# Constants made ahead of the pairs, and the second norm's odd tile with its variance on ScalarE and its row on VectorE

## The chip, the cores and the metric

The kernel runs on one core of one Trainium2 chip. A core has five engines that run their own instruction streams and meet at semaphores: TensorE (PE in the profile, with its weight loads as PEld), VectorE (DVE), ScalarE (ACT), GpSimd (POOL) and SyncE (SP, which issues DMAs). The metric is the device time of one execution in microseconds, lower is better; given is the median of three runs.

## What is computed

A cross attention block and a mixture of experts, each behind a layer norm without weights, and each added to its input. `x` is 4 x 1024 x 256, the context 4 x 64 x 192, and there are 8 experts with a hidden size of 1024.

```python
x = x + xattn(layernorm(x), ctx_768, Wq, bq, Wk, bk, Wv, bv)     # 64 keys per batch, one head of 256
x = x + ffn(layernorm(x), Wg, W1, b1, W2, b2)

def ffn(x, ...):                       # x: 4096 tokens of 256
    gates = softmax(xf @ Wg.T)         # 8 experts
    topw, topi = top_k(gates, 2)
    C = round(2 * T * 1.05 / 8)        # slots of one expert; later tokens are dropped
    ... # tokens go to the slots of their experts in order of choice and token
    h = gelu(buf @ W1 + b1); y = h @ W2 + b2
    out = sum over the two choices of topw * y[slot]
```

## The kernel before

**The tiles.** The 4096 tokens make 32 tiles of 128, taken in 16 pairs of two tiles, t = 0 and t = 1. A first part goes through the pairs (attention, second norm, gates) and, between them, routes the tokens in four chunks of eight tiles. A second part then runs the experts: 24 units of three tiles, gathered by slot, with float32 products split into a high and a low part, so that TensorE makes three matmuls for one.

**The pairs.** `step1(s)` stands in each engine's stream and is run for s = 0 to 21 (`STEPS`). It works on several pairs at once, each at another stage: in step s TensorE transposes pair s and makes the scores of pair s-1, ScalarE takes the sum of squares of pair s-1 (L610) and the exponentials of pair s-2 (L620), VectorE scales the scores of pair s-2 (L928) and takes their maximum (L941), and TensorE makes the attended values of pair s-3 (L1211). VectorE adds these to `x` as `x1` of pair s-4 (L911, one instruction for each tile). GpSimd turns the sums of squares of pair s-1 into `rstd1` with two small instructions (L462, L464).

**The second norm.** For pair s-4, VectorE takes bn_stats (L936) and bn_aggr (L956) of both tiles. GpSimd makes `var2`, `nmean2`, `rstd2` and `shift2` of the pair from them (L470 to L475), and then the normalised row of tile 0 (L480). The row of tile 1 is made by ScalarE one step later, for pair s-5 (L627). The rows hold 256 values and 8 gate logits, which come out of the value matrix of the attention (`ROW` is 264). A further column of the scores' matrix already gives the negative mean of `x`, scaled, in column `ROW` of `x_sb` (`XW` is 265). Before the change it is used in the first norm alone.

**The routing.** Every second step from 7 on, VectorE takes the gates of a batch of four tiles (gmax, gsub, gsum, ginv, rows). For chunk c, it chooses the two experts in step 10 + 4c (L816 to L829), finds the slots two steps later (L837 to L841, which wait for TensorE's placing, L1241), and makes one-hot matrices in that step and the next (L852 to L859). The last chunk follows after the steps. From there a chain on VectorE and TensorE leads to `slot_token` (L1018) and to the first gather.

**Constants and weights.** GpSimd makes the constants of the routing in nine parts, `routing_constants(0)` to `(8)`, one at the head of each of its steps 0 to 8. ScalarE makes `iota_slot` in steps 4 and 5 (L630) and the high parts of the first expert's weights in steps 8 to 15 (L562, L566).

**What sets the order.** Each engine runs its instructions in the order of the code, and an instruction that waits for a semaphore holds all behind it. `keep_warm` (L1173) are products of zeros on TensorE that fill its gaps in steps 4 to 15.

Of the kernel before, what the change touches and what calls it, by code (L numbers as in the profile page):

```python
# [20 lines left out]
P = 128  # L21
# [4 lines left out]
ALU = mybir.AluOpType  # L26
# [14 lines left out]
def xattn_moe(nc, x, ctx, Wq, bq, Wk, bk, Wv, bv, Wg, W1, b1, W2, b2, out):  # L41
# [22 lines left out]
    XW = ROW + 1  # L64
    XR = 8
# [13 lines left out]
    with ExitStack() as stack:  # L79
# [55 lines left out]
        wv_sb = tmp("wv_sb", [P, 2, ROW])  # L135
# [7 lines left out]
        bv_sb = tmp("bv_sb", [P, ROW])  # L143
# [7 lines left out]
        v_sb = tmp("v_sb", [P, B, 2, ROW])  # L151
# [3 lines left out]
        wgT = tmp("wgT", [P, KD, E])  # L155
# [4 lines left out]
        ssq = tmp("ssq", [P, 2, 2])  # L160
        var1 = tmp("var1", [P, 2, 2])
# [7 lines left out]
        x1 = tmp("x1", [P, X1, 2, ROW])  # L169
# [65 lines left out]
        xg_copied = sem("xg_copied")  # L235
        ssq_made, var1_made, rstd1_made = sem("ssq_made"), sem("var1_made"), sem("rstd1_made")
# [13 lines left out]
        mean_col_made = sem("mean_col_made")  # L250
        same_choice_made = sem("same_choice_made")
# [148 lines left out]
        def _(pool):  # L400
# [17 lines left out]
            const(pool.memset(gathered[:], 0.0))  # L418
# [33 lines left out]

            def step1(s):
                if s < 9:
                    routing_constants(s)
# [9 lines left out]
                if due(s, 4):  # L465
                    p = s - 4
                    r = p % 2
                    pool.wait_ge(mv2_made, p + 1)
                    pool.wait_ge(rows1_made, p)
                    pool.tensor_scalar(var2[:, r], mv2[:, r, :, 1], 1.0, EPS, ALU.mult, ALU.add)  # L470
                    pool.tensor_scalar(nmean2[:, r], mv2[:, r, :, 0], -1.0, 0.0, ALU.mult, ALU.add).then_inc(var2_made, 1)
# [8 lines left out]
                    pool.tensor_scalar(rows[:, p % RR, 0], x1[:, p % X1, 0], rstd2[:, r, 0:1], shift2[:, r, 0:1], ALU.mult, ALU.add).then_inc(rows0_made, 1)  # L480
# [22 lines left out]
            for ring in range(X1):  # L503
                pool.wait_ge(x1_stored[ring], 16 * (PAIRS // X1 + 1))
            pool.wait_ge(slots_ready, 1)
# [35 lines left out]
        def _(act):  # L541

            act.sem_inc(rows1_made, 1)
# [42 lines left out]
            def step1(s):  # L586
# [41 lines left out]
                if 4 <= s < 4 + TOP_K:  # L628
                    act.wait_ge(routing_consts, 4)
                    act.activation(iota_slot[:, s - 4], iota_odd[:], ACT.Copy, scale=(0.5 / P, -0.5 / P)[s - 4]).then_inc(iota_scaled, 1)  # L630
# [7 lines left out]
                if 8 <= s < 16:  # L638
                    if s == 8:
                        act.wait_ge(w1_in, 16)  # L640
                    if s == 12:
                        act.wait_ge(w2_in, 16)
                    (w1_high, w2_high)[s // 4 - 2](0, 0, s % 4)
# [75 lines left out]
        def _(dve):  # L719

            for begun in (y_summed, y_ready):
                dve.sem_inc(begun, UT)

# [6 lines left out]
            dve.memset(wv_sb[CR:P, 1, :], 0.0).then_inc(padded, 1)  # L730
            dve.memset(zeros_bf[:], 0.0).then_inc(zeroed, 1)

# [25 lines left out]
            dve.tensor_copy(wgT[:], g_ps.rearrange("p (k e) -> p k e", k=KD)).then_inc(small_copied, 1)  # L758
# [17 lines left out]
            def value_gates():  # L776

                dve.wait_ge(prep_pe, 10)
                dve.wait_ge(wv_in, 48)
                dve.tensor_copy(wv_sb[:, :, D:ROW], bank[4][:, 0:2 * E].rearrange("p (n e) -> p n e", n=2)).then_inc(vg_copied, 1)  # L780
                dve.tensor_copy(bv_sb[:, D:ROW], bank[4][:, 2 * E:3 * E]).then_inc(vg_copied, 1)

            def values(two):
# [4 lines left out]
                for b in (2 * two, 2 * two + 1):  # L788
                    made = slice(b % 2 * KEYS, (b % 2 + 1) * KEYS)
                    for t in range(2):  # L790
                        dve.tensor_tensor(v_sb[t * KEYS:(t + 1) * KEYS, b, t], bank[5 + 2 * two][made, 0:ROW], bv_sb[made], ALU.add).then_inc(values_made, 1)
# [106 lines left out]
            def step1(s):  # L898
                if due(s, 4):
# [10 lines left out]
                    for t in range(2):  # L910
                        ins = dve.scalar_tensor_tensor(out=x1[:, p % X1, t], in0=ps_att[t][:, 0:ROW], scalar=pinv[:, r, t:t + 1],  # L911
                                                       in1=x_sb[:, p % XR, t, 0:ROW], op0=ALU.mult, op1=ALU.add)
                    ins.then_inc(x1_made, 1)
                if due(s, 3):
# [16 lines left out]
                if due(s, 4):  # L931
# [18 lines left out]
                if due(s, 4):  # L950
# [146 lines left out]
        def _(pe):  # L1097
# [51 lines left out]
            def value_gates():  # L1149

                pe.wait_ge(wvT_copied, 1)
                pe.wait_ge(bv_wide_made, KD)
                for c in range(2):
                    for h in range(KD):
                        pe.matmul(bank[4][:, c * E:(c + 1) * E], wvT[:, h, c * P:(c + 1) * P], wgT[:, h, :], start=(h == 0), stop=(h == KD - 1))
# [222 lines left out]
```

## Time and profile before

| | us |
|---|---|
| median of three runs (548.79 to 549.38) | 548.81 |
| the profiled execution | 549.23 |
| its span, from the first to the last instruction | 547.5 |

Where the span goes, by stage (busy us of each engine, and TensorE's mean granted clock as a share of full speed):

| stage, us | what runs | PE | DVE | ACT | POOL | clock |
|---|---|---|---|---|---|---|
| 0 to 12.30 | loads, weights turned and folded | 6.72 | 6.67 | 2.56 | 8.21 | 1.00 |
| 12.30 to 30.59 | steps 0 to 5 | 16.67 | 11.66 | 12.81 | 10.10 | 1.00 |
| 30.59 to 45.48 | steps 6 to 9 | 14.27 | 10.60 | 13.83 | 12.62 | 1.00 |
| 45.48 to 92.00 | steps 10 to 20 with the routing | 36.42 | 39.54 | 32.45 | 29.67 | 0.86 |
| 92.00 to 116.00 | end of the routing, first gather | 19.02 | 16.30 | 5.72 | 5.91 | 0.62 |
| 116.00 to 547.50 | experts | 414.50 | 236.78 | 182.83 | 197.90 | 0.98 |

A row of the timeline gives the start and the duration of an instruction, its engine and line, what it writes and reads, and in brackets how long its engine sat idle before it and what ended that. The two instructions of a line that are merged into one row (x2) start one after the other; the duration is that of both. The next instruction of an engine can start a little before the one ahead has ended.

### The profile page before, as it was taken

The numbers are of one execution on the slowest core, as the hardware profiler recorded it, in microseconds if no ns is written. First come the engines' busy times: TensorE is split into PE (matmuls) and PEld (weight loads), VectorE is DVE, ScalarE is ACT, GpSimd is POOL, SyncE is SP. The second block draws the span as 40 slices with busy tenths as digits, with TensorE's granted clock in tenths as the row PEclk, the third lists the DMA queues.
The fourth block names the chain that finished last, engine by engine and source line by source line (L and its number), as shares of the span: only waits on it lengthen the run. The fifth ranks groups of instructions, "written<-read, shape, count | busy, mean of one in ns | idle before, by whom it ended". The sixth has DMA issues, their size and how long they took to land. (4 is left out here: it accounts for less than half of the span.)

```text
span 547.5 us, 11270 instructions
## 1 busy us (share of the span) xinstructions
PE 507.6 (93%) x3577; PEld 479.9 (88%) x3577; DVE 321.6 (59%) x910; ACT 250.2 (46%) x597; POOL 264.4 (48%) x309
## 2 busy tenths in 40 slices
PE   5998875999999999999999999999999999999970
PEld 4877653599999999999999999999999999999970
DVE  5578978846565575556556546664666546554330
ACT  2788954234453454445444534443454344443320
POOL 5588644070364535554544644545446355542332
PEclk9999985599999999999999999999999999999995
DMA  7745333143444245233432452345244323231221
GB/s 212 239 141 185 123 135 121 40 127 132 116 83 95 38 117 136 45 53 106 125 62 33 117 133 43 79 90 124 48 116 105 69 38 50 50 49 19 30 24 19
DMA packets 41777, 50.18 MB, mean 92 GB/s; under 512 B 6167, under 2 KB 37495, under 8 KB 41743
## 3 DMA queue, kind: packets, MB, share of 16 engines
q0 software_dynamic: 14944, 18.05, 19.7%
q1 hardware_dynamic: 25439, 31.18, 17.4%
q10 hardware_dynamic: 1360, 0.53, 0.4%
q8 instruction: 17, 0.28, 0.2%
q14 instruction: 17, 0.14, 0.1%
HBM read 32.14 MB, written 17.59 MB: 91 GB/s over the span
## 5 line engine op out<-in xcount | busy, mean ns | idle before, releaser
L532 POOL DMA_INDIRECT out_dram<-y_out,unit_token x72 | 119.3, 1657 | 197.8 <-DMA out_dram<-y_out,unit_token 98.5
L669 ACT ACTIVATE h_f<-bank,b1T 128x384 f32<-128x384 f32 (+1 forms) x192 | 107.1, 559 | 187.2 <-PE bank L1300 185.9
L1037 DVE CAST h_hi<-h_f 128x384 fp32r<-128x384 f32 (+1 forms) x192 | 72.3, 377 | 165.8 <-ACT h_f L669 163.8
L1317 PE MATMUL bank<-w_hi,h_hi 128*128 128x256 f32 (+1 forms) x576 | 164.2, 285 | 0.0
L1319 PE MATMUL bank<-w_hi,h_lo 128*128 128x256 f32 (+1 forms) x576 | 162.3, 282 | 0.0
L1318 PE MATMUL bank<-w_lo,h_hi 128*128 128x256 f32 (+1 forms) x576 | 162.1, 281 | 0.0
L1296 PE MATMUL bank<-in_hi,w_hi 128*128 128x384 f32 (+1 forms) x384 | 125.4, 327 | 0.1
L1300 PE MATMUL bank<-in_lo,w_hi 128*128 128x384 f32 (+1 forms) x384 | 125.3, 326 | 0.0
L1297 PE MATMUL bank<-in_hi,w_lo 128*128 128x384 f32 (+1 forms) x384 | 125.2, 326 | 0.0
L1318 PEld LDWEIGHTS bank<-w_lo,h_hi 128*128 128x128 f32 (+1 forms) x576 | 104.6, 182 | 0.7
L1317 PEld LDWEIGHTS bank<-w_hi,h_hi 128*128 128x128 f32 (+1 forms) x576 | 104.4, 181 | 0.5
L1319 PEld LDWEIGHTS bank<-w_hi,h_lo 128*128 128x128 f32 (+1 forms) x576 | 104.8, 182 | 0.0
L1042 DVE TENSOR_TENSOR h_lo<-h_f,h_hi 128x384 fp32r<-128x384 f32 (+1 forms) x192 | 99.8, 524 | 0.0
L495 POOL DMA_INDIRECT gathered<-rows_scratch,unit_token x63 | 67.9, 1077 | 29.6 <-POOL unit_token L487 16.8
L1296 PEld LDWEIGHTS bank<-in_hi,w_hi 128*128 128x128 f32 x384 | 72.4, 189 | 0.4 <-issue 0.4
L1297 PEld LDWEIGHTS bank<-in_hi,w_lo 128*128 128x128 f32 x384 | 72.3, 188 | 0.0
L1300 PEld LDWEIGHTS bank<-in_lo,w_hi 128*128 128x128 f32 x384 | 72.1, 188 | 0.2 <-DVE in_lo L1028 0.2
L682 ACT ACTIVATE y_out<-y_sum,gate_of 128x256 f32<-128x256 f32 (+1 forms) x72 | 36.5, 507 | 45.6 <-DVE y_sum L1051 37.5
L1051 DVE TENSOR_TENSOR y_sum<-bank,b_wide 128x256 f32<-128x256 f32 (+1 forms) x72 | 29.9, 415 | 12.4 <-PE bank L1319 12.4
L1211 PE MATMUL bank<-v_sb,pT 128*128 128x264 f32 x64 | 20.3, 444 | 10.1 <-issue 6.7
L1028 DVE TENSOR_TENSOR in_lo<-bank,in_hi 128x384 fp32r<-128x384 f32 (+1 forms) x48 | 23.0, 519 | 5.5 <-ACT in_hi L660 5.5
L1211 PEld LDWEIGHTS bank<-v_sb,pT 128*128 128x128 f32 x64 | 11.8, 206 | 14.6 <-ACT pT L592 6.6
(162 smaller groups left out, 553.7 us busy)
## 6 DMA issues: line engine op xcount, KB each, us to landing
w_raw<-in_L_ffn_W_dram SPq DMA_DIRECT2D x16, 1024.0 KB, 5.3
rows_scratch<-rows SPq DMA_DIRECT2D x8, 528.0 KB
out_dram<-x SPq DMA_DIRECT2D x16, 256.0 KB
x_sb<-in_x_dram SPq DMA_DIRECT2D x15, 256.0 KB, 3.5
out_dram<-y_out,unit_token POOLq DMA_INDIRECT x72, 3.9
b_wide<-in_L_ffn_b_dram SPq DMA_DIRECT2D x8, 128.0 KB, 3.2
gathered<-rows_scratch,unit_token POOLq DMA_INDIRECT x63, 3.0
wq_sb<-in_L_xattn_Wq_dram ACTq DMA_DIRECT2D x1, 256.0 KB, 3.8
```

The costliest lines, as they stand in the source:

```text
L495: pool.indirect_dma_start(gathered[0:n_rows, ring, j, :], None, rows_dram[:, :], bass.IndirectOffsetOnAxis(ap=unit_token[0:n_rows, index, ...
L532: pool.indirect_dma_start(out[:, :], bass.IndirectOffsetOnAxis(ap=unit_token[0:n_rows, u, j:j + 1], axis=0), y_out[0:n_rows, j, :], None, ...
L669: act.activation(h_f32[:, chunk % 3, 0:N], ps_up[chunk % 3][:, 0:N], ACT.Gelu, bias=cols(b1T, HC * e + c, 1)).then_inc(gelu_made, 1)
L682: act.activation(y_out[0:m, j], y_sum[0:m, j], ACT.Copy, scale=gate_of[0:m, u % 3, j:j + 1]).then_inc(y_ready, 1)
L1037: dve.tensor_copy(h_hi[u % 2][:, c, 0:N], h_f32[:, chunk % 3, 0:N]).then_inc(h_hi_made, 1)
L1042: dve.tensor_tensor(h_lo[u % 2][:, c, 0:N], h_f32[:, chunk % 3, 0:N], h_hi[u % 2][:, c, 0:N].bitcast(F32), ALU.subtract).then_inc(h_lo_mad ...
L1296: pe.matmul(to, w1_hi[par][:, k, cut], hi, start=(k == 0), stop=False)
L1297: pe.matmul(to, w1_lo[par][:, k, cut], hi, start=False, stop=False)
L1300: ins = pe.matmul(to, w1_hi[par][:, k, cut], lo, start=False, stop=(k == KD - 1))
L1317: pe.matmul(to, hi, w2_hi[par][:, c, :], start=(c == 0), stop=False)
L1318: pe.matmul(to, hi, w2_lo[par][:, c, :], start=False, stop=False)
L1319: ins = pe.matmul(to, lo, w2_hi[par][:, c, :], start=False, stop=(c == HC - 1))
```

## The change

Four things change together.

- GpSimd's nine parts of the routing constants stand ahead of its first step, part 2 first. ScalarE's two `iota_slot` copies stand ahead of its first step too. The `gathered` memset goes from GpSimd to VectorE's start.
- The matrices of values and gates get the mean as one more column (265 in place of 264), so that `x1` holds its own scaled negative mean in column `ROW`. GpSimd takes `nmean2` from there.
- The variance of tile 1 in the second norm is made by ScalarE, with a Square that adds up its output, after the exponentials of the same step. VectorE's bn_stats and bn_aggr stay for tile 0 alone. GpSimd waits for both (`mv2_made` and `ssq2_made`).
- The row of tile 1 goes from the end of ScalarE's step to VectorE, between `x1` and the reciprocal. The first expert's weight casts on ScalarE go from steps 8 to 15 into steps 14 to 21.

```diff
-            const(pool.memset(gathered[:], 0.0))
...
+            for part in (2, 0, 1, 3, 4, 5, 6, 7, 8):
+                routing_constants(part)
+
             def step1(s):
-                if s < 9:
-                    routing_constants(s)
...
                     pool.wait_ge(mv2_made, p + 1)
+                    pool.wait_ge(ssq2_made, p + 1)
                     pool.wait_ge(rows1_made, p)
                     pool.tensor_scalar(var2[:, r], mv2[:, r, :, 1], 1.0, EPS, ALU.mult, ALU.add)
-                    pool.tensor_scalar(nmean2[:, r], mv2[:, r, :, 0], -1.0, 0.0, ALU.mult, ALU.add).then_inc(var2_made, 1)
+                    pool.tensor_scalar(nmean2[:, r], x1[:, p % X1, :, ROW], float(D) ** 0.5, 0.0, ALU.mult, ALU.add).then_inc(var2_made, 1)
...
+            act.wait_ge(routing_consts, 1)
+            for k in range(TOP_K):
+                act.activation(iota_slot[:, k], iota_odd[:], ACT.Copy, scale=(0.5 / P, -0.5 / P)[k]).then_inc(iota_scaled, 1)
...
-                if due(s, 5):
-
-                    p = s - 5
-                    act.wait_ge(shift2_made, p + 1)
-                    act.wait_ge(*stored(p))
-                    act.activation(rows[:, p % RR, 1], x1[:, p % X1, 1], ACT.Identity, scale=rstd2[:, p % 2, 1:2], bias=shift2[:, p % 2, 1:2]).then_inc(rows1_made, 1)
...
+                if due(s, 4):
+                    p = s - 4
+                    act.wait_ge(x1_made, p + 1)
+                    if p > 1:
+                        act.wait_ge(var2_made, p - 1)
+                    act.activation(squares2[:, p % 2], x1[:, p % X1, 1, 0:D], ACT.Square, scale=float(D) ** -0.5, bias=x1[:, p % X1, 1, ROW:XW], accum_out=mv2[:, p % 2, 1, 1:2]).then_inc(ssq2_made, 1)
...
-                if 8 <= s < 16:
-                    if s == 8:
+                if s >= STEPS - 8:
+                    i = s - (STEPS - 8)
+                    if i == 0:
                         act.wait_ge(w1_in, 16)
...
+            dve.memset(gathered[:], 0.0).then_inc(gathered_zeroed, 1)
...
+                if due(s, 5):
+
+                    p = s - 5
+                    dve.wait_ge(shift2_made, p + 1)
+                    dve.wait_ge(*stored(p))
+                    dve.tensor_scalar(rows[:, p % RR, 1], x1[:, p % X1, 1, 0:ROW], rstd2[:, p % 2, 1:2], shift2[:, p % 2, 1:2], ALU.mult, ALU.add).then_inc(rows1_made, 1)
                 if due(s, 3):
                     p = s - 3
                     dve.wait_ge(probs_made, p + 1)
...
-                    for t in range(2):
-                        ins = dve.bn_stats(stat2[:, p % 2, t], x1[:, p % X1, t, 0:D])
-                    ins.then_inc(stats2_made, 1)
+                    dve.bn_stats(stat2[:, p % 2, 0], x1[:, p % X1, 0, 0:D]).then_inc(stats2_made, 1)
...
-                    for t in range(2):
-                        ins = dve.bn_aggr(mv2[:, p % 2, t], stat2[:, p % 2, t])
-                    ins.then_inc(mv2_made, 1)
+                    dve.bn_aggr(mv2[:, p % 2, 0], stat2[:, p % 2, 0]).then_inc(mv2_made, 1)
...
-                        ins = pe.matmul(ps_att[t][:, 0:ROW], pT[:, p % 2, :], v_sb[:, p // PB, t], start=True, stop=True)
+                        ins = pe.matmul(ps_att[t][:, 0:XW], pT[:, p % 2, :], v_sb[:, p // PB, t], start=True, stop=True)
```

VectorE in step 6, a plain one, before (x is x1 or x_sb, stat and mv the statistics, bank a PSUM bank):

```order
L911 SCALAR_TENSOR_TENSOR x<-bank,pinv,x_sb 128x264 x2
L917 RECIPROCAL pinv<-psum_row 128x2
L928 SCALAR_TENSOR_TENSOR score<-bank,rstd,c_sb 128x64 x2
L936 BN_STATS stat<-x 128x6 x2
L941 TENSOR_REDUCE nmax<-score 128x2
L956 BN_AGGR mv<-stat 128x2 x2
```

VectorE in the same step after:

```order
L920 SCALAR_TENSOR_TENSOR x<-bank,pinv,x_sb 128x265 x2
L928 TENSOR_SCALAR rows<-x,rstd,shift 128x264
L932 RECIPROCAL pinv<-psum_row 128x2
L943 SCALAR_TENSOR_TENSOR score<-bank,rstd,c_sb 128x64 x2
L950 BN_STATS stat<-x 128x6
L954 TENSOR_REDUCE nmax<-score 128x2
L968 BN_AGGR mv<-stat 128x2
```

The row of tile 1, of the pair before that of x1, now stands ahead of the reciprocal and the scores.

ScalarE in step 6, before (squares of pair 5, prob the exponentials of pair 4, rows the row of tile 1 of pair 1):

```order
L592 COPY pT<-bank 128x128
L597 COPY x_sb<-bank 128x2x9
L602 COPY xT<-bank 128x512
L610 ACTIVATE squares,ssq<-x_sb 128x256 x2
L620 ACTIVATE prob,psum_row<-score,nmax 128x64 x2
L627 ACTIVATE rows<-x,shift,rstd 128x264
```

ScalarE in the same step after:

```order
L600 COPY pT<-bank 128x128
L605 COPY x_sb<-bank 128x2x9
L610 COPY xT<-bank 128x512
L618 ACTIVATE squares,ssq<-x_sb 128x256 x2
L628 ACTIVATE prob,psum_row<-score,nmax 128x64 x2
L635 ACTIVATE squares,mv<-x 128x256
```

In the place of the row of pair 1 stands the Square of pair 2, behind the exponentials.

## Rows read from the trace of the kernel before

**Rows 1.** Timeline: start us, duration us, engine, line, operation; VectorE in step 9.

```profile
43.76 0.48 DVE L928 SCALAR_TENSOR_TENSOR score<-bank,rstd,c_sb 128x64 f32<-128x64 f32 x2 [1.08 <-issue]
```

**Rows 2.** Timeline of ScalarE, the second half of step 8.

```profile
40.89 0.49 ACT L610 ACTIVATE squares<-x_sb 128x256 bf16<-128x256 f32 x1
41.28 0.19 ACT L610 ACTIVATION_READ_ACCUMULATOR squares<-x_sb 128x1 f32 x1
41.38 0.34 ACT L620 ACTIVATE prob<-score,nmax 128x64 f32<-128x64 f32 x1
...
42.04 0.60 ACT L627 ACTIVATE rows<-x,shift,rstd 128x264 f32<-128x264 f32 x1
```

**Rows 3.** Timeline of all engines, steps 10 and 11 of VectorE.

```profile
48.12 0.27 DVE L941 TENSOR_REDUCE nmax<-score 128x2 f32<-128x128 f32 x1
...
51.26 0.89 DVE L911 SCALAR_TENSOR_TENSOR x<-bank,pinv,x_sb 128x264 f32<-128x264 f32 x2
...
52.07 0.15 DVE L917 RECIPROCAL pinv<-psum_row 128x2 f32<-128x2 f32 x1
...
52.51 0.74 DVE L936 BATCH_NORM_STATS2 stat<-x 128x6 f32<-128x256 f32 x2
...
53.17 0.27 DVE L941 TENSOR_REDUCE nmax<-score 128x2 f32<-128x128 f32 x1
...
53.48 0.35 ACT L620 ACTIVATE prob<-score,nmax 128x64 f32<-128x64 f32 x1 [1.32 <-DVE nmax L941]
```

**Rows 4.** Timeline of VectorE in step 12, with the slots of chunk 0.

```profile
55.76 0.27 DVE L941 TENSOR_REDUCE nmax<-score 128x2 f32<-128x128 f32 x1
...
57.23 0.29 DVE L837 TENSOR_TENSOR picked<-bank,hot 128x128 f32<-128x128 f32 x1 [0.67 <-PE bank L1241]
...
59.85 0.89 DVE L911 SCALAR_TENSOR_TENSOR x<-bank,pinv,x_sb 128x264 f32<-128x264 f32 x2
```

**Rows 5.** Timeline of ScalarE: the exponentials of pairs 3, 8 and 15.

```profile
30.56 0.35 ACT L620 ACTIVATE prob<-score,nmax 128x64 f32<-128x64 f32 x1 [0.33 <-DVE nmax L941]
...
48.61 0.35 ACT L620 ACTIVATE prob<-score,nmax 128x64 f32<-128x64 f32 x1
...
81.83 0.35 ACT L620 ACTIVATE prob<-score,nmax 128x64 f32<-128x64 f32 x1 [3.69 <-DVE nmax L941]
```

**Rows 6.** Timeline: ScalarE's and GpSimd's first instructions for the pairs.

```profile
13.13 0.59 ACT L602 COPY xT<-bank 128x512 f32<-128x512 f32 x1 [2.61 <-PE bank L1203]
...
17.37 0.19 POOL L462 TENSOR_SCALAR var<-ssq 128x2 f32<-128x2 f32 x1 [7.47 <-ACT squares L610]
```

**Rows 7.** Groups of GpSimd, 17 to 46 us: busy us, mean ns, idle before.

```profile
L448 POOL TENSOR_SCALAR later<-same_choice 128x256 bf16<-128x256 f32 x2 | 1.7, 863 | 0.0
...
L433 POOL IOTA trash<- 128x1 f32 x1 | 0.1, 127 | 0.0
```

**Rows 8.** Timeline of VectorE ahead of the pairs: the centring of Wg.

```profile
7.49 0.34 DVE L740 TENSOR_SCALAR wg_mid<-wg_sb,wg_mean 8x256 f32<-8x256 f32 x1
```

**Rows 9.** Timeline of GpSimd in step 8, the second norm's instructions.

```profile
39.78 0.19 POOL L470 TENSOR_SCALAR var<-mv 128x2 f32<-128x2 f32 x1
...
41.08 0.20 POOL L475 TENSOR_TENSOR shift<-nmean,rstd 128x2 f32<-128x2 f32 x1
41.38 0.61 POOL L480 TENSOR_SCALAR rows<-x,rstd,shift 128x264 f32<-128x264 f32 x1
```

**Rows 10.** Timeline of TensorE, steps 15 and 16: attention of pair 12, placing of chunk 1.

```profile
70.17 1.16 PE L1211 MATMUL bank<-v_sb,pT 128*128 128x264 f32 x4
...
76.64 0.33 PE L1241 MATMUL bank<-later,tile_counts 128*128 128x384 bf16 x1
```

**Rows 11.** Timeline of VectorE, steps 18 to 20.

```profile
84.18 0.16 DVE L917 RECIPROCAL pinv<-psum_row 128x2 f32<-128x2 f32 x1
...
87.98 0.89 DVE L911 SCALAR_TENSOR_TENSOR x<-bank,pinv,x_sb 128x264 f32<-128x264 f32 x2
...
91.52 0.29 DVE L837 TENSOR_TENSOR picked<-bank,hot 128x128 f32<-128x128 f32 x1 [0.57 <-PE bank L1241]
```

More of the change, by code:

```diff
@@ L64, in xattn_moe @@
     XW = ROW + 1
+    EW = E + 1
     XR = 8
@@ L160, in xattn_moe @@
         ssq = tmp("ssq", [P, 2, 2])
+        squares2 = tmp("squares2", [P, 2, D], BF16)
         var1 = tmp("var1", [P, 2, 2])
@@ L250, in xattn_moe @@
         mean_col_made = sem("mean_col_made")
+        gathered_zeroed = sem("gathered_zeroed")
         same_choice_made = sem("same_choice_made")
@@ L479, in step1 @@
                     pool.wait_ge(*stored(p))
-                    pool.tensor_scalar(rows[:, p % RR, 0], x1[:, p % X1, 0], rstd2[:, r, 0:1], shift2[:, r, 0:1], ALU.mult, ALU.add).then_inc(rows0_made, 1)
+                    pool.tensor_scalar(rows[:, p % RR, 0], x1[:, p % X1, 0, 0:ROW], rstd2[:, r, 0:1], shift2[:, r, 0:1], ALU.mult, ALU.add).then_inc(rows0_made, 1)
             for s in range(STEPS):
@@ L504, in _ @@
                 pool.wait_ge(x1_stored[ring], 16 * (PAIRS // X1 + 1))
+            pool.wait_ge(gathered_zeroed, 1)
             pool.wait_ge(slots_ready, 1)
@@ L722, in _ @@
                 dve.sem_inc(begun, UT)
+            dve.sem_inc(rows1_made, 1)
             dve.memset(zeros[:], 0.0).then_inc(zeroed, 1)
@@ L730, in _ @@
             dve.memset(wv_sb[CR:P, 1, :], 0.0).then_inc(padded, 1)
+            dve.memset(wgT[:, :, E:EW], -float(D) ** -1.5).then_inc(padded, 1)
             dve.memset(zeros_bf[:], 0.0).then_inc(zeroed, 1)
+            dve.memset(gathered[:], 0.0).then_inc(gathered_zeroed, 1)
             dve.wait_ge(prep_pe, 1)
@@ L790, in values @@
                     for t in range(2):
-                        dve.tensor_tensor(v_sb[t * KEYS:(t + 1) * KEYS, b, t], bank[5 + 2 * two][made, 0:ROW], bv_sb[made], ALU.add).then_inc(values_made, 1)
+                        dve.tensor_tensor(v_sb[t * KEYS:(t + 1) * KEYS, b, t], bank[5 + 2 * two][made, 0:XW], bv_sb[made], ALU.add).then_inc(values_made, 1)
             n = 0
@@ L910, in step1 @@
                     for t in range(2):
-                        ins = dve.scalar_tensor_tensor(out=x1[:, p % X1, t], in0=ps_att[t][:, 0:ROW], scalar=pinv[:, r, t:t + 1],
-                                                       in1=x_sb[:, p % XR, t, 0:ROW], op0=ALU.mult, op1=ALU.add)
+                        ins = dve.scalar_tensor_tensor(out=x1[:, p % X1, t], in0=ps_att[t][:, 0:XW], scalar=pinv[:, r, t:t + 1],
+                                                       in1=x_sb[:, p % XR, t], op0=ALU.mult, op1=ALU.add)
                     ins.then_inc(x1_made, 1)
+                if due(s, 5):
[3 more added lines that the diff above has]
+                    dve.tensor_scalar(rows[:, p % RR, 1], x1[:, p % X1, 1, 0:ROW], rstd2[:, p % 2, 1:2], shift2[:, p % 2, 1:2], ALU.mult, ALU.add).then_inc(rows1_made, 1)
                 if due(s, 3):
@@ L1152, in value_gates @@
                 pe.wait_ge(bv_wide_made, KD)
+                pe.wait_ge(padded, 4)
                 for c in range(2):
                     for h in range(KD):
-                        pe.matmul(bank[4][:, c * E:(c + 1) * E], wvT[:, h, c * P:(c + 1) * P], wgT[:, h, :], start=(h == 0), stop=(h == KD - 1))
+                        pe.matmul(bank[4][:, c * EW:(c + 1) * EW], wvT[:, h, c * P:(c + 1) * P], wgT[:, h, :], start=(h == 0), stop=(h == KD - 1))
                 for h in range(KD):
-                    ins = pe.matmul(bank[4][:, 2 * E:3 * E], bv_wide[:, h, :], wgT[:, h, :], start=(h == 0), stop=(h == KD - 1))
+                    ins = pe.matmul(bank[4][:, 2 * EW:3 * EW], bv_wide[:, h, :], wgT[:, h, :], start=(h == 0), stop=(h == KD - 1))
                 ins.then_inc(prep_pe, 1)
@@ L1166, in values @@
                 for c in range(2):
-                    ins = pe.matmul(bank[5 + 2 * two][:, 0:ROW], ctxT[:, c, two * P:(two + 1) * P], wv_sb[:, c, :], start=(c == 0), stop=(c == 1))
+                    ins = pe.matmul(bank[5 + 2 * two][:, 0:XW], ctxT[:, c, two * P:(two + 1) * P], wv_sb[:, c, :], start=(c == 0), stop=(c == 1))
                 ins.then_inc(prep_pe, 1)
```

25 lines of the change are left out of this document (11 added, 14 removed).

## The prediction

> **What bounds the kernel now.** Read the table of stages first. The expert stage from 116 us on is TensorE's own work, and the change touches nothing in it, so its length is taken as it is. All of the change lies in the 16 pairs and the routing ahead of it. There the table shows no engine full: ScalarE leads up to about step 9, VectorE after it. What sets the pace must therefore be read from waits. In [rows 1] VectorE starts the scores of pair 5 only 1.08 us after it went idle. It waits for rstd1 of that pair, and GpSimd was late with it because it had just done a piece of the routing constants. ScalarE runs without a gap through its step [rows 2]. From step 10 on, VectorE carries the routing on top of the norm [rows 3, 4]. So before, three engines run side by side and the pace of a plain step is 3.6 us (18.05 for the five from pair 3 to pair 8, [rows 5]). No engine waits within a step for the second norm: GpSimd makes shift2 of a pair at the end of a step, and the row of tile 1 that uses it stands at the very end of ScalarE's next step.
>
> **The change, part by part.** Step s handles pair s in its transposes, s-2 in its softmax, s-4 in x1 and the statistics, s-5 in the rows of tile 1.
>
> Ahead of the pairs, cost 0. GpSimd is idle for 7.47 us before its first variance; the eleven groups of constants that it now runs earlier go from 1.7 to 0.1 us, about 7.3 together, and the `gathered` memset has left it [rows 6, 7]. ScalarE's two iota_slot copies fall into its wait of 2.61 for the first transposes [rows 6], VectorE's memset into its wait for the context's. If a piece of this is too long, the first pair starts at most 1 us later, which I keep as a bound. The weight casts move from steps 8 to 15 into 14 to 21, where ScalarE waits for VectorE's maxima anyway, as in step 11 with 1.32 us [rows 3].
>
> ScalarE's own work stays: a Square with its sum, 0.49 us to the next instruction (40.89 to 41.38), takes the place of the row, which lasts 0.60 [rows 2]. On VectorE a bn_stats (0.33: half of the 0.66 from 52.51 to 53.17, [rows 3]) and a bn_aggr (0.08, an estimate: half of a reciprocal's 0.15, [rows 3]) go, and the row comes, 128x264 float32 with two column scalars. The trace has no such instruction on VectorE. The nearest is the centring of Wg [rows 8], 256 elements from SBUF with a column scalar, 0.34 us on its own. Instructions here follow each other about 0.04 sooner than they last, so I take **0.30**. The bounds are half a bn_stats pitch, 0.17, and one x1 instruction, 0.41 (half of the 0.81 from 51.26 to 52.07, [rows 3]).
>
> Beside that row, first what the page would make of it. The Trainium skill, "VectorE: DVE Perf Modes", section "The perf-mode tier table (the rule you actually need)", gives a float32 tensor_scalar in SBUF two elements per cycle, and the section on the TRN2 errata of the same page 58 cycles on top; 58 + 132 cycles at the page's 0.96 GHz are an estimate of 0.20 us, and the sum below would be 1.2 us smaller (12 rows on the path). By the same formula the Wg row would be 0.19, and it measures 0.34, so the sum goes by the row.
>
> The order matters more. The new row stands on VectorE between x1(s-4) and the reciprocal, ahead of score(s-2) and nmax(s-2). It waits for shift2(s-5). GpSimd makes that in step s-1, and there its four small instructions now also wait for the Square, which ScalarE issues **after** the exponentials of step s-1. Those wait for nmax of step s-1. Queued behind the wait on VectorE are the scores and maxima of step s, and ScalarE's next exponentials wait for them. So a loop closes over one step:
>
> - two exponentials 0.66 (41.38 to 42.04), Square to the end of its accumulator read 0.58 (40.89 to 41.47) [rows 2]
> - to GpSimd 0.08, variance to shift2 1.50 (39.78 to 41.28) [rows 9], to VectorE 0.08. The two 0.08 are estimates between the 0.04 from nmax to the exponential [rows 3] and the 0.10 from shift2 to GpSimd's own row [rows 9]
> - row 0.30, reciprocal and scores 0.44 (52.07 to 52.51), bn_stats 0.33, nmax 0.27, to ScalarE 0.04 [rows 3]
>
> That is **4.28 us for a plain step**. GpSimd has room in it. From the end of nmax to the release of the row it is 2.94; in a plain step VectorE has only some 0.4 of gates and 0.81 of x1 to do until then, and idles for 1.7. In a routed step its own work is longer than 2.94 and the wait is hidden.
>
> Now along the exponentials of each pair [rows 5]:
>
> - Pair 3 to pair 8, plain steps: 18.05 us before (30.56 to 48.61). After, 5 x 4.28 = 21.40: **+3.35**. Taking the constants off GpSimd gives nothing back here, as the loop is longer than what they held up.
> - Pair 8 to pair 15: 33.22 before (48.61 to 81.83). After: a step with the choice takes 2.87 from nmax to x1 (48.39 to 51.26, [rows 3]), 0.81 for x1, and 1.34 for row to nmax: 5.02. Then a plain one, 4.28. Then the slots: 3.82 from nmax to x1 less a wait of 0.67 for TensorE, which I take as gone because TensorE goes on while VectorE waits (56.03 to 59.85, [rows 4]), so 3.15 + 0.81 + 1.34 = 5.30. Then 4.28 (the one-hots fit in). Then a choice, after which TensorE's placing of chunk 1 paces, as it did before: exponential to x1 2.83, x1 0.89, to the attention product 0.05, from there to the placing 6.47 (70.17 to 76.64, [rows 10]), 0.37 to VectorE, 2.62 to the next x1 (57.23 to 59.85), then 0.81 + 1.34 + 0.04: 15.42. Sum 34.30: **+1.08**.
> - Pair 15 to the slots of chunk 2 at 91.52: 9.69 before. After: the row of pair 13 at 2.90, 0.30 for it, 3.47 from the reciprocal to x1(15) (84.18 to 87.98 less a bn_stats, [rows 11]); x1 0.89, then the same path as in the loop, 0.05 + 0.58 + 0.08 + 1.50 + 0.08, and 0.30, since the row of pair 15 now stands ahead of these slots; then three short gate instructions, an estimate of 0.6 from the 0.16 of a reciprocal [rows 11] and its wait. Together 10.75: **+1.06**. Before, ScalarE made that row beside it.
> - One bn_aggr less, 0.08, in five steps where VectorE's work paces: **-0.40**.
>
> From 91.52 on the routing is one chain on VectorE that the change leaves alone. Sum: 3.35 + 1.08 + 1.06 - 0.40 = **+5.1 us**. The profiled execution took 549.23 (its span is 547.5), 0.42 above the median of the three runs, 548.81. So I expect 554.3 under the profile and **553.9** in the median.
>
> **Rivals.**
>
> *The row is also held by GpSimd's row (slower still).* shift2 releases GpSimd's row of tile 0 and VectorE's row of tile 1 at once. In [rows 9] GpSimd's starts 0.10 after shift2 and lasts 0.61. If it keeps VectorE's out until it ends, each of the 9 places where VectorE waits for shift2 (7 plain steps, pairs 13 and 15) costs up to 0.61 more: +5.5, 559.4. For it: the two start within some 0.02 us of each other. Against it: it decides only if GpSimd is first. The Trainium skill, "SBUF — State Buffer", section "Who interferes with whom", says that a two-port VectorE instruction and a GpSimd one take an exclusive lock and that the one issued first keeps it; no row here has this pair of instructions side by side. I give it 12%.
>
> *The back part gives it back (no change).* If from pair 8 on the routing always runs ahead far enough that shift2 is never late, the two plain steps there cost 2.55 instead of 4.28 and the last stretch keeps its time: 5.1 - 3.5 - 1.1 = +0.5, 549.3. For it: before, a plain step between routed ones was that short (nmax at 53.17 and 55.76, [rows 3, 4]). Against it: shift2 of step s-1 cannot be earlier than 2.94 after that step's own nmax, whatever was done before. 8%.
>
> *The wait is never late (faster).* Then each of 16 steps saves 0.33 + 0.08 - 0.30 = 0.11 on VectorE, 1.8 in all, and the waits for rstd1 of the kind of [rows 1] go with the constants, at most 1.08 in each of three steps: -5, about 544. The point from which it decides is a path from nmax to shift2 shorter than VectorE's 1.2 us up to the end of x1; it is 2.94 by rows. 10%, mostly for an order of events that I misread.
>
> **How the numbers follow.** The forecast has 70%. Its own range: 12 rows at 0.17 to 0.41 give -1.6 to +1.3, releases at 0.04 or 0.10 in seven loops -0.6 to +0.3, so 551.5 to 555.6. The lock rival is on the same side: slower 0.82, same 0.08, faster 0.10, where 0.2% (1.1 us) is about what a measurement of this kernel can tell from no change. The range reaches up over the lock rival and down a little below the forecast's own: 550.5 to 560.0; the faster case and most of the unchanged one stay outside.
>
> **What would show it.** In the changed trace: VectorE's new row with an idle time ahead of it, released by GpSimd's shift2, some 1.5 us in each step from 6 to 10; exponentials of pairs 3 to 8 spaced by 4.3; no wait of VectorE for rstd1; the slots of chunk 2 at about 96.6 in place of 91.52, and the expert stage as long as before. The step is wrong if that idle time is missing, if the row lasts far from 0.34, or if the exponentials come more often than each 4 us. If TensorE's granted clock fell inside the pairs because its steps are longer, the back part would be slower than priced.

## The result, and the profile after

The changed kernel is slower: 555.0 us in the median (554.88 to 556.43) against 548.93 for the kernel before, measured beside it. The ratio is 1.0118, 95% interval 1.0104 to 1.0133. A second measurement in another group of runs gave 556.66, 1.0128 (1.0105 to 1.0151). The profiled execution took 555.08, with a span of 553.2.

First the table of stages of the changed kernel: after the stretch its length, then busy us of PE, PEld, DVE, ACT and POOL with the instructions, TensorE's granted clock, DMA share and GB/s. The cuts are the exponentials of pairs 3 and 8, the slots of chunk 2 and the first expert matmul.

```profile
30.74:52.73 21.99, 19.32 (x131) 15.12 (x130) 12.57 (x54) 15.74 (x67) 14.41 (x36) 1.00 0.53 166
52.73:98.31 45.58, 33.50 (x182) 23.70 (x181) 36.95 (x153) 29.62 (x114) 25.86 (x63) 0.86 0.34 118
98.31:122.50 24.19, 18.74 (x106) 12.36 (x106) 16.69 (x50) 6.01 (x11) 5.38 (x6) 0.63 0.21 68
122.50:553.20 430.70, 414.61 (x3018) 408.86 (x3018) 235.61 (x584) 182.72 (x367) 197.82 (x163) 0.98 0.34 77
```

Pair 3 to pair 8 takes 21.99 in place of 18.05 [rows 5], and the slots of chunk 2 come at 98.31 in place of 91.52 [rows 11]. From there on nothing is lost: the last two stretches, 24.19 and 430.70, were 24.41 and 431.57 before. So the whole loss, 6.79 us, lies in the pairs, and no engine is full in them. (The span grows by only 5.7, as those two stretches are 1.09 shorter here; the last section shows that they differ by so much without any edit.) The waits tell why; here those of the stretch from 12 to 100 us (engine and tile, line, releaser, us in all, times, longest).

```profile
DVE rows L928 <- POOL shift L480: 15.2, 10, 2.2
ACT prob L628 <- DVE nmax L954: 14.4, 11, 3.4
POOL var L475 <- issue: 14.4, 14, 2.5
```

Three engines now wait some 15 us each: VectorE for GpSimd's shift2, ScalarE for VectorE's maxima, GpSimd ahead of var2. (The last one's releaser is ScalarE's Square: in run e11 below, where this wait stands by itself, the profile names it.) The timeline shows that these are one circle. Pair 6 to pair 7 is:

```profile
44.01 0.35 ACT L628 ACTIVATE prob<-score,nmax 128x64 f32<-128x64 f32 x1 [1.16 <-DVE nmax L954]
...
44.69 0.49 ACT L635 ACTIVATE squares<-x 128x256 bf16<-128x256 f32 x1
...
45.09 0.19 ACT L635 ACTIVATION_READ_ACCUMULATOR squares<-x 128x1 f32 x1
...
45.42 0.19 POOL L475 TENSOR_SCALAR var<-mv 128x2 f32<-128x2 f32 x1 [1.02 <-issue]
...
46.72 0.19 POOL L480 TENSOR_TENSOR shift<-nmean,rstd 128x2 f32<-128x2 f32 x1
46.95 0.42 DVE L928 TENSOR_SCALAR rows<-x,rstd,shift 128x264 f32<-128x264 f32 x1 [1.47 <-POOL shift L480]
47.28 0.16 DVE L932 RECIPROCAL pinv<-psum_row 128x2 f32<-128x2 f32 x1
47.36 0.46 DVE L943 SCALAR_TENSOR_TENSOR score<-bank,rstd,c_sb 128x64 f32<-128x64 f32 x2
47.73 0.42 DVE L950 BATCH_NORM_STATS2 stat<-x 128x6 f32<-128x256 f32 x1
48.06 0.27 DVE L954 TENSOR_REDUCE nmax<-score 128x2 f32<-128x128 f32 x1
48.37 0.35 ACT L628 ACTIVATE prob<-score,nmax 128x64 f32<-128x64 f32 x1 [1.16 <-DVE nmax L954]
```

Read it as a chain: exponentials, Square, GpSimd's variance to shift2, VectorE's row, scores and maximum, and the next exponentials, 4.36 after the first. Each member waits for the one ahead of it, and none has slack.

### The profile page after: what moved, and what is told of

Read it like the earlier page. It is cut to its first block and busy times, and to the rows that moved or that the text cites. A ratio compares the mean times of both kernels' runs of the same rounds, so it can differ in the third digit from the quotient of the medians.

```text
span 553.2 us, 11285 instructions
## 1 busy us (share of the span) xinstructions
PE 510.9 (92%) x3577; PEld 480.7 (87%) x3577; DVE 322.4 (58%) x896; ACT 250.9 (45%) x613; POOL 262.5 (47%) x308
## 3 DMA queue, kind: packets, MB, share of 16 engines
q0 software_dynamic: 14944, 18.05, 18.4%
## 5 line engine op out<-in xcount | busy, mean ns | idle before, releaser
L1048 DVE CAST h_hi<-h_f 128x384 fp32r<-128x384 f32 (+1 forms) x192 | 70.9, 370 | 167.1 <-ACT h_f L675 165.1
L1223 PE MATMUL bank<-v_sb,pT 128*128 128x265 f32 x64 | 20.3, 444 | 10.7 <-issue 8.4
```

What stands on the lines that cost most here:

```text
L1048: dve.tensor_copy(h_hi[u % 2][:, c, 0:N], h_f32[:, chunk % 3, 0:N]).then_inc(h_hi_made, 1)
```

## The experiments

Each run's time is compared with the kernel before in its own group. The table puts beside it what its one profiled execution shows: from the exponentials of pair 3 to pair 8, from pair 8 to pair 15, and when the slots of chunk 3 are reached ("third slots" in the expectations). The column from 8 to 15 has to be read with care: in e1, e2, e4 and e6 to e11 TensorE's granted clock falls for a time between pairs 8 and 12, in the other profiles it is 1.00 there (see e8 and e9).

| kernel | 3 to 8 | 8 to 15 | slots of chunk 3 | median | ratio (95%) |
|---|---|---|---|---|---|
| before | 18.05 | 33.22 | 99.10 | 548.93 | 1 |
| changed | 21.99 | 34.65 | 105.90 | 555.0 | 1.0118 (1.0104 to 1.0133) |
| e1, row at the end | 17.20 | 34.27 | 99.74 | 550.84 | 1.0026 (1.0008 to 1.0045) |
| e2, Square first | 18.58 | 34.78 | 101.88 | 551.72 | 1.0033 (1.0016 to 1.0050) |
| e3, constants alone | 17.22 | 32.50 | 97.39 | 547.67 | 0.9971 (0.9953 to 0.9988) |
| e4, no Square | 18.94 | 35.64 | 104.39 | 554.93 | 1.0100 (1.0074 to 1.0127) |
| e5, row on ScalarE | 17.85 | 31.89 | 97.81 | 548.1 | 0.9974 (0.9961 to 0.9987) |
| e6, casts back | 22.01 | 35.95 | 107.06 | 556.54 | 1.0127 (1.0109 to 1.0146) |
| e7, constants and casts | 16.85 | 34.14 | 98.93 | 547.57 | 0.9965 (0.9949 to 0.9981) |
| e8, even columns | 22.01 | 35.25 | 106.98 | 557.57 | 1.0150 (1.0132 to 1.0168) |
| e9, changed again | 22.04 | 35.01 | 106.19 | 556.66 | 1.0128 (1.0105 to 1.0151) |
| e10, GpSimd +1 | 23.07 | 36.49 | 109.02 | 559.31 | 1.0185 (1.0156 to 1.0213) |
| e11, GpSimd -1 | 20.20 | 34.84 | 103.77 | 554.09 | 1.0083 (1.0060 to 1.0106) |
| e12, both orders | 18.35 | 31.89 | 99.14 | 549.36 | 0.9996 (0.9984 to 1.0008) |

### e10 and e11: GpSimd's path, one instruction longer and one shorter

If the loop holds, one small instruction on GpSimd must show in every plain step. If GpSimd has the slack that its 14.4 us of waits suggest, it must not.

```diff
 e10          pool.tensor_scalar(var2[:, r], mv2[:, r, :, 1], 1.0, EPS, ...)
+             pool.tensor_scalar(spare2[:, r], x1[:, p % X1, :, ROW], float(D) ** 0.5, 0.0, ...)
              pool.tensor_scalar(nmean2[:, r], x1[:, p % X1, :, ROW], float(D) ** 0.5, 0.0, ...)
 e11          pool.wait_ge(mv2_made, p + 1)
+             pool.tensor_scalar(nmean2[:, r], x1[:, p % X1, :, ROW], float(D) ** 0.5, 0.0, ...)
              pool.wait_ge(ssq2_made, p + 1)
              pool.tensor_scalar(var2[:, r], mv2[:, r, :, 1], 1.0, EPS, ...)
-             pool.tensor_scalar(nmean2[:, r], ...)
```

> The changed kernel with one small instruction more on GpSimd between var2 and nmean2 (a second copy of nmean2 into a spare buffer). It costs GpSimd some 0.25. Loop theory: GpSimd's path from the Square to shift2 is in the loop, so each plain step is 0.25 to 0.27 longer: pairs 3 to 8 23.2 to 23.4 instead of 21.99, and with the plain steps of the back part and the last stretch, 9 places in all, the whole 2.2 to 2.4 more: about 557.3. Rival: GpSimd has the slack (it waits about 1.0 ahead of each var2) and takes it up there: nothing changes, 555.

> The opposite edit: the changed kernel with nmean2, which needs only x1, ahead of GpSimd's wait for ScalarE's Square, so that one instruction of 0.25 leaves the path from the Square to shift2. Loop theory: pairs 3 to 8 20.6 to 20.8, the whole 2.2 less: about 552.8. Rival (slack on GpSimd, or an engine's load sets the step): 21.9 and 555.

GpSimd's and VectorE's timeline in e10:

```profile
45.72 0.19 POOL L476 TENSOR_SCALAR var<-mv 128x2 f32<-128x2 f32 x1 [1.02 <-issue]
45.98 0.19 POOL L477 TENSOR_SCALAR spare<-x 128x2 f32<-128x2 f32 x1
46.23 0.19 POOL L478 TENSOR_SCALAR nmean<-x 128x2 f32<-128x2 f32 x1
...
47.51 0.42 DVE L930 TENSOR_SCALAR rows<-x,rstd,shift 128x264 f32<-128x264 f32 x1 [1.72 <-POOL shift L482]
```

and in e11:

```profile
47.09 0.19 POOL L473 TENSOR_SCALAR nmean<-x 128x2 f32<-128x2 f32 x1
47.96 0.19 POOL L476 TENSOR_SCALAR var<-mv 128x2 f32<-128x2 f32 x1 [0.68 <-ACT squares L635]
48.23 0.69 POOL L478 TENSOR_TENSOR rstd<-var,minus_half 128x2 f32<-128x2 f32 x1
...
49.24 0.42 DVE L928 TENSOR_SCALAR rows<-x,rstd,shift 128x264 f32<-128x264 f32 x1 [1.36 <-POOL shift L480]
```

The extra instruction takes 0.25 (45.98 to 46.23), GpSimd still waits 1.02 ahead of var2 as in the changed kernel, and a plain step goes from 4.36 to 4.61 (44.31 to 48.92). One instruction less, and it is 4.04 (46.62 to 50.66). Against the changed kernel of the same group (556.66) the whole is 2.65 longer and 2.57 shorter, where 2.2 to 2.4 and 2.2 were expected. The stretch from pair 3 to 8 came out just below what was expected in both (23.07 and 20.20, for 23.2 to 23.4 and 20.6 to 20.8). In e11 a plain step gains 0.32, more than the instruction's 0.25: var2 starts 0.08 after the end of the Square's read there (47.88 to 47.96), in the changed kernel 0.14. A wait of 1.0 us on GpSimd is no slack here: it waits for a Square that is itself waiting for it, around the circle.

### e5: the row back on ScalarE

```diff
 ScalarE, behind the Square
+                if due(s, 5):
+                    act.wait_ge(shift2_made, p + 1)
+                    act.activation(rows[:, p % RR, 1], x1[:, p % X1, 1, 0:ROW], ACT.Identity, ...)
 VectorE, between x1 and the reciprocal
-                if due(s, 5):
-                    dve.wait_ge(shift2_made, p + 1)
-                    dve.tensor_scalar(rows[:, p % RR, 1], ...)
```

> The changed kernel with one part undone: the row of tile 1 goes back to ScalarE, one step later, behind the Square. Constants, Square and late casts stay. Loop theory: VectorE no longer waits for shift2, so the loop over Square, GpSimd and row is open; what sets a plain step is then ScalarE's own work, its 3.1 us of the changed kernel plus 0.50 for the row, so exponentials of pairs 3 to 8 some 3.6 apart (18 for the five), VectorE has 0.75 less to do in a routed step, and the whole is 546.5 to 549. Load theory (ScalarE's Square, not the wait, made the step longer): pairs 3 to 8 take over 20 and the whole is 552 or more.

ScalarE's timeline, with the row and without a wait:

```profile
37.52 0.33 ACT L629 ACTIVATE prob<-score,nmax 128x64 f32<-128x64 f32 x1
...
38.18 0.49 ACT L636 ACTIVATE squares<-x 128x256 bf16<-128x256 f32 x1
...
38.67 0.59 ACT L642 ACTIVATE rows<-x,shift,rstd 128x264 f32<-128x264 f32 x1
...
40.98 0.34 ACT L629 ACTIVATE prob<-score,nmax 128x64 f32<-128x64 f32 x1
```

548.1: all of the loss is gone, though ScalarE now has the Square and the row, more than in either kernel. Its steps are 3.46 here and 3.57 in the mean. So it is not ScalarE's load; the row's place on VectorE is what costs (VectorE's load, the row's 0.33, stays in e12 below, and the loss is gone there too). The rest of the change, taken together, is worth a little, 0.9974 (0.9961 to 0.9987), no more than the constants alone (e3).

### e1, e2 and e12: the work where the change puts it, in another order

e1 moves VectorE's row to the end of its step, e2 the Square ahead of the exponentials, e12 does both.

```diff
 e1, VectorE: after one_hots(...), the last thing of the step
+                if due(s, 5):
+                    dve.wait_ge(shift2_made, p + 1)
+                    dve.tensor_scalar(rows[:, p % RR, 1], ...)
 e2, ScalarE: ahead of the wait for nmax
+                if due(s, 4):
+                    act.wait_ge(x1_made, p + 1)
+                    act.activation(squares2[:, p % 2], ..., accum_out=mv2[:, p % 2, 1, 1:2])
```

> The changed kernel with VectorE's row of tile 1 moved from between x1 and the reciprocal to the very end of VectorE's step, nothing else. Loop theory (the row's wait for shift2 stands ahead of the scores and closes a loop of about 4.36 us per plain step): the wait now stands behind the maxima, exponentials of plain steps come every 3.3 to 3.6 us again, and the row of pair 15 no longer stands ahead of the slots of chunk 2. That gives back all of the 6 us and the constants' gain on top: 546 to 549. Rival, contention (the row on VectorE and GpSimd's row slow each other, wherever the row stands): the row is still there, so the time stays at 553 to 555. Rival, load (one more column, the memset, the moved casts): also 554 to 555.

> The changed kernel with ScalarE's Square of the second norm moved ahead of the exponentials of the same step; VectorE's row stays where the change put it. Loop theory: shift2 no longer hangs on the maxima of its step, only on x1; from the end of x1 to the release of the row are then 0.05 + 0.58 + 0.08 + 1.50 + 0.08 = 2.3 us, less than a step, so the wait ahead of the row goes in the plain steps. The row of pair 15 still stands ahead of the slots of chunk 2 and costs about 1. 547 to 550. Contention or load: 553 to 555, since the same instructions run on the same engines.

> The changed kernel with both orders mended: ScalarE's Square ahead of the exponentials, and VectorE's row of tile 1 at the end of its step. All the work stays on the engines that the change gave it. Loop theory: no wait for shift2 on VectorE; the plain steps are paced by ScalarE and the maxima, 3.2 to 3.7 each, and the whole is between the row alone moved (550.8) and the constants alone (547.7), since the Square holds the exponentials up in the routed steps. Rival: the two edits add up only in part, and the whole is 551 or more, as with the Square alone moved.

e1 opens the loop in the plain steps (17.20), as forecast, but the whole is 550.84, nearly 2 above the range. The loss is in the back part. From pair 11 to 12 the profile has 5.57, where e12 has 4.40: TensorE's granted clock is 0.72 in that step, its products take longer, and ScalarE's next copy waits for one of them:

```profile
59.74 1.53 PE L1223 MATMUL bank<-v_sb,pT 128*128 128x265 f32 x4 [1.85 <-issue]
61.06 1.70 PE L1185 MATMUL bank<-zeros_bf 128*128 128x256 bf16 x7
...
64.28 0.27 ACT L600 COPY pT<-bank 128x128 f32<-128x128 f32 x1 [1.60 <-PE bank L1208]
```

That this also holds the other executions of e1 up, and so the median, is not shown.

e2 only shortens the loop, and its 551.72 is above its range too. VectorE still waits for shift2:

```profile
DVE rows L928 <- POOL shift L480: 9.8, 8, 2.0
```

The plain steps fall to 3.7. The expectation had left out GpSimd's own order: in a plain step its var2 (42.59) starts only behind its rstd1 of the first norm (41.81, 0.69 long). The routed part stays where it was (34.78), but the step from pair 9 to 10 runs at a granted clock of 0.77 and takes 5.90, against 4.35 at 1.00 in the changed kernel, so the order's own worth there is not to be read from it. e12 has no such wait but one of 0.4, and comes out level with the kernel before, inside what was expected. So in a good order the whole change, with the same work on the same engines, costs nothing, and gains nothing; the constants alone gave 0.9971 (0.9953 to 0.9988), and whether the rest takes that back is left open by intervals that overlap. The slots of chunk 3 follow those of chunk 2 by 8.1 in e1 and e12 and by 7.6 in the others; why was not tried.

### e4: the Square taken out of the loop, the row left

```diff
-                    pool.wait_ge(ssq2_made, p + 1)
 ScalarE
-                    act.activation(squares2[:, p % 2], ...).then_inc(ssq2_made, 1)
 VectorE: bn_stats and bn_aggr
+                    for t in range(2):
```

> The changed kernel with both variances of the second norm on VectorE again (bn_stats and bn_aggr of two tiles, no Square on ScalarE); the row of tile 1 stays ahead of the scores on VectorE. Loop theory: the loop stays, but it runs from nmax through bn_aggr (0.1 to 0.3) straight to GpSimd, without 0.66 for the exponentials and 0.58 for the Square: 0.3 + 0.08 + 1.55 + 0.08 + 0.33 + 0.44 + 0.66 + 0.27, about 3.6 to 3.7 in place of 4.36 for a plain step. Five early ones and two later give back about 5 us, two more bn_stats and bn_aggr in some six steps paced by VectorE take 2 or so: 550 to 552.5. Contention: unchanged or slower than 555, since VectorE has more to do.

The plain steps are 3.79 in the mean in place of 4.4, as the loop without the Square would have it, and the wait remains:

```profile
ACT prob L627 <- DVE nmax L949: 12.2, 10, 4.0
DVE rows L921 <- POOL shift L479: 7.8, 8, 1.5
```

But the whole is 554.93, above the range. Against the changed kernel's first profile pairs 3 to 8 win 3.05, pairs 8 to 15 lose 0.99 (35.64), and the slots of chunk 3 still come 1.51 earlier; against its second median (556.66) the whole is 1.7 shorter. So about half of what the front part won is kept. VectorE has the second bn_stats and bn_aggr again in the steps where it paces, but 0.73 of the 0.99 lies in the step from pair 9 to 10, at a granted clock of 0.77. How much of the miss belongs to either was not tried.

### e3, e6 and e7: constants and casts

e3 is the kernel before with the constants, `iota_slot` and the `gathered` memset moved as in the change, and nothing else. e7 adds the late casts. e6 is the changed kernel with the casts back:

```diff
-                if s >= STEPS - 8:
-                    i = s - (STEPS - 8)
+                if 8 <= s < 16:
+                    i = s - 8
```

> The kernel before with the first part of the change alone: GpSimd's routing constants and ScalarE's two iota_slot copies ahead of the pairs, and the memset of gathered on VectorE. The waits of VectorE for rstd1 in steps 7 to 10 (0.7, 1.1, 0.6 us and the like) should go: 546 to 548.5, 0.5 to 2.5 us faster than before. If GpSimd's own step of 3.3 us paces those steps anyway, or ScalarE's, no more than 0.5. Load theory (this part costs time): 549 to 551.

> The kernel before with two parts of the change only: constants, iota_slot and the gathered memset ahead of the pairs, and the casts in steps 14 to 21. With the constants alone the exponentials of steps 8 and 9 came 3.37 and 3.48 apart, the plain ones ahead 3.2 to 3.5. ScalarE paces those steps, so two casts of 0.50 leave them: up to 0.5 us less at pair 8, nothing after (VectorE paces there): 547.0 to 547.7, third slots at 96.9 to 97.4. Rival: the last steps have no room on ScalarE for casts, and the whole is 548 or more.

> The changed kernel with the first expert's weight casts back in steps 8 to 15. The prediction put their move at nothing. In the changed kernel ScalarE waits 1.2 us for each maximum in a plain step, and a cast takes 0.50, so it hides there: 554.5 to 555.5, third slots within 0.5 of 105.90. Rival: the casts in steps 14 to 21 hurt the last stretch (pair 15 to the slots of chunk 2, 10.93 against 10.75 forecast); then putting them back gives 0.5 to 1 us.

The constants alone are faster than both kernels, 547.67: the longest wait of VectorE's scores for rstd1 falls from 1.08 [rows 1] to 0.38, and pairs 3 to 8 take 17.22. The casts are worth nothing that can be measured: e7 has 547.57, and e6's ratio is that of the changed kernel (e9). In both profiles the slots of chunk 3 come later than was expected: at 98.93 in e7, for 96.9 to 97.4, and in e6 1.2 later than in the first profile of the changed kernel. In both, steps of the back part run at a lower granted clock (0.76 from pair 9 to 10 in e7; 0.79 there and 0.78 from pair 11 to 12 in e6); e9 bears on it.

### e8 and e9: the cost of the new row, and the clock

```diff
-        x1 = tmp("x1", [P, X1, 2, XW])
+        x1 = tmp("x1", [P, X1, 2, XW + 1])
```

> The changed kernel with x1 stored at a pitch of 266 columns instead of 265, so that the rows of tile 1 begin at an even column; nothing else differs. It measures the disputed cost of VectorE's new row (0.42 us, pitch 0.33). If the odd start keeps VectorE from its faster rate, the row falls towards the 0.20 us that the Trainium skill's page VectorE: DVE Perf Modes gives by its tier table, and with some 12 rows on the path the whole is about 553.5. If the instruction takes one element after the other here whatever the start, it stays at 0.42 and the whole at 555.0.

> The changed kernel itself, beside the other runs of this group on the same chip: 554.5 to 556.5. Its earlier profile and those of the casts put back and of the even columns agree up to pair 9, and the two then lose 1.06 at pair 10, where TensorE's attention products take 2.1 in place of 1.13. If that drop of the granted clock belongs to those two edits, it is absent here again; if it comes and goes with the execution, it may be here, with the third slots 1.1 later than 105.90.

VectorE's timeline in e8, the same step:

```profile
47.43 0.42 DVE L928 TENSOR_SCALAR rows<-x,rstd,shift 128x264 f32<-128x264 f32 x1 [1.47 <-POOL shift L480]
47.76 0.16 DVE L932 RECIPROCAL pinv<-psum_row 128x2 f32<-128x2 f32 x1
```

The row takes 0.42 and 0.33 to the next instruction, to the hundredth what it takes at an odd column. So the start is not what sets its rate. The whole, 557.57, is above both times that were expected; in its profile pair 3 is already 0.46 late (31.20), which was not followed up.

e8 and e6 lost time at pair 10. e9, the changed kernel itself, loses most of it too, so neither edit is needed for it. First the changed kernel's earlier profile, in TensorE's timeline and in the table of the stretch (the granted clock is the third figure from the end):

```profile
56.54 1.13 PE L1223 MATMUL bank<-v_sb,pT 128*128 128x265 f32 x4 [2.22 <-issue]
```

```profile
56.40:59.80 3.40, 3.26 (x24) 2.88 (x25) 2.55 (x12) 1.56 (x9) 1.35 (x5) 1.00 0.96 303
```

and the same in e9:

```profile
56.45 2.10 PE L1223 MATMUL bank<-v_sb,pT 128*128 128x265 f32 x4 [2.22 <-issue]
```

```profile
56.40:59.80 3.40, 3.35 (x14) 2.48 (x15) 2.45 (x11) 1.38 (x7) 1.37 (x5) 0.57 0.95 299
```

The same instructions after the same 2.22 us of idle time run at the upper level (2.4 GHz, granted 1.00) in one execution; in the other the stretch has 0.57 in the mean, near the lower level (1.2 GHz). Pair 10 comes 5.15 after pair 9 in e9, 4.35 in the earlier profile. Pair 11 then comes sooner (4.83 for 5.27), and the slots of chunk 3 are 0.29 later, not 1.1 as the expectation had it.

The earlier profile is the exception. Of the six profiles that have the loop in full (the changed kernel, e6 and e8 to e11), five show this fall: from pair 9 to 10 they have a granted clock of 0.69 to 0.84 and take 5.15 to 5.42. TensorE had been idle for 2.2 us ahead of it in each. In the kernel before, e3 and e12, idle times of up to 1.71 in the same part are followed by no fall; in e7 a fall follows 1.62, so the length alone does not decide. Whether the longer step brings the fall on was not tried.

## Why the prediction was right, and where it was off

**Side and mechanism.** The forecast was 553.9, slower, from a loop that closes over one step through the row on VectorE. The loop is there, e10 and e11 move it by 0.25 and 0.32 per step as it must, and e5 removes it by undoing that one place. The size was 1.1 short of 555.0, and 2.8 short of the second median, which lies above the forecast's own range (551.5 to 555.6; its terms add up to 551.7 to 555.5) and inside the stated one only by the part that was kept for the lock rival. That the first median came so near has some luck in it: the pairs lost 6.79 where +5.1 was summed, and the two later stretches happened to be 1.09 shorter.

**Where the size was off.** The sum gave +5.1 for the slots of chunk 2, the trace has +6.79:

| term | forecast | measured |
|---|---|---|
| start, to pair 3 | 0 | +0.18 |
| pair 3 to 8 | +3.35 | +3.94 |
| pair 8 to 15, with one bn_aggr less | +1.08 - 0.40 | +1.43 |
| pair 15 to the slots of chunk 2 | +1.06 | +1.24 |

- *The plain step*, 4.28 by forecast, is 4.36. From the end of the Square's read to GpSimd's start it takes 0.14 (45.28 to 45.42), where 0.08 was estimated, and the row takes 0.33 to the next instruction, not 0.30; from shift2 to VectorE it is 0.04 instead of 0.08. One step of the five, pair 4 to 5, took 4.55, which no term of the forecast foresaw: GpSimd's nmean2 starts 0.45 after var2 there (36.51 to 36.96) instead of 0.25, and the profile names no releaser.
- *The credit for one bn_aggr less* was the wrong step: -0.40 was booked on top of steps that were already priced from rows, and nothing of it appears. A single bn_aggr takes 0.12 to the next instruction (52.70 to 52.82) where the two took 0.16 (48.39 to 48.55), and from the end of a maximum to x1 it is 2.86 (52.69 to 55.55) where 2.87 was priced. Without the credit the back part would have been +1.08 against +1.43.
- *The row's cost.* The estimate from the page VectorE: DVE Perf Modes of the Trainium skill was 0.20, by its section "The perf-mode tier table (the rule you actually need)" and the one on the TRN2 errata. The trace has 0.33 (46.95 to 47.28), about as much where GpSimd's row does not run beside it (0.32, 56.36 to 56.68), so the measurement decides here. The row of Wg [rows 8] was the better guide for that step, though the new row lasts 0.42 where Wg's lasts 0.34, and Wg's was not on its own (last section).

**The other steps.** The waits of VectorE for shift2 were forecast at some 1.5 in steps 6 to 10; they are 1.47 to 2.25, and ten in all where nine were counted. No wait for rstd1 is left from 27 us on. The weight casts cost nothing (e6, e7). The constants were put at nothing ahead of the pairs, with a bound of 1 us; the first pairs come 0.18 later, and e3 shows that alone they bring 1.6 in the median. That this gain cannot show while the loop holds was part of the forecast. The prediction's last sentence, that the clock might fall inside the pairs, does not apply to the first profile: 0.86 from 52.73 to 98.31, as in the table before. It does to e9, whose step from pair 9 to 10 has 0.84 and takes 0.80 longer than in the first; its slots of chunk 3 come only 0.29 later.

**The rivals.** *The lock.* In each of the ten places where VectorE waited for shift2 its row starts first (46.95) and GpSimd's 0.07 or 0.08 later. GpSimd's is stretched, and not held up to the other's end; where it starts first (29.03), VectorE's is:

```profile
29.03 0.56 POOL L485 TENSOR_SCALAR rows<-x,rstd,shift 128x264 f32<-128x264 f32 x1
29.20 0.55 DVE L928 TENSOR_SCALAR rows<-x,rstd,shift 128x264 f32<-128x264 f32 x1
...
47.02 0.69 POOL L485 TENSOR_SCALAR rows<-x,rstd,shift 128x264 f32<-128x264 f32 x1
...
56.36 0.41 DVE L928 TENSOR_SCALAR rows<-x,rstd,shift 128x264 f32<-128x264 f32 x1
```

In this profile whichever starts second takes 0.13 longer (0.69 for 0.56, 0.55 for 0.42), so the +5.5 of this rival is not there. The Trainium skill, "SBUF — State Buffer", section "Who interferes with whom", lets a VectorE instruction with at most one SBUF input, outside the two-port modes, run without contention. Whether this row is outside them no run shows; the measured 0.13 is neither nothing nor a lock to the end. *The back part gives it back:* it does not, each plain step there took 4.35 and 4.43. *The wait is never late:* it is, ten times.

## What to carry to other kernels

Before an instruction is moved to an engine with free time, look at what it waits for and at what stands behind it in that engine's order: here an instruction of 0.33 us in each step cost some 7 us in all (e5 against the changed kernel's first median), since its wait closed a circle through three engines. In such a circle every engine shows idle time and none has slack; adding one small instruction to the suspected path and taking one away tells the two apart at once. And try the parts alone: one part of this change is a gain of 0.3% that the other part hid.

## What the runs showed of the hardware that was not expected

- Two rows of 128x264 float32 on VectorE and GpSimd side by side lengthen the later one by 0.13 us and leave the earlier one as it is, in the changed kernel's profile. It is not so everywhere: in e12 GpSimd's row at 40.69 starts 0.07 ahead of VectorE's and is the longer one, 0.75 for 0.41.
- The centring of Wg took 0.34 in the kernel before [rows 8], where a GpSimd memset ended 0.15 after its start, and 0.66 with GpSimd's iota of 1.96 us beside it:

```profile
5.66 1.96 POOL L435 IOTA iota_odd<- 128x1024 bf16 x1
...
7.10 0.66 DVE L749 TENSOR_SCALAR wg_mid<-wg_sb,wg_mean 8x256 f32<-8x256 f32 x1
```

In nine of the thirteen profiles with this iota it starts at 7.01 to 7.30, lasts 0.46 to 0.68, and ends 0.14 to 0.18 after the iota whenever it started; in three it starts at 7.41 to 7.52 and lasts 0.34 or 0.35.

- The level of TensorE's clock after one and the same idle time differs between two executions of one program (1.13 and 2.10 us for the same four products, e9). A profile of a single execution can therefore be 0.80 us longer in one step without any edit (5.15 for 4.35); medians and several profiles are needed below that.
- From the slots of chunk 3 to the end of the span, the fourteen profiles (the two kernels and e1 to e12) take 447.3 to 448.9, with no order by edit: this spread of 1.6 stands in every comparison of spans.
